# Four gathers of every fourth slab leave out 1, 2, 4 and 8 rows, which SyncE brings

**Trace summary.** How to read it: one execution, slowest core, us unless ns; L and a number is a source line. 1 busy time by engine, 2 the same in 40 slices (tenths; PEclk the granted TensorE clock), 3 DMA queues, 4 the chain that set the end, 5 groups by cost and what they waited for, 6 DMA issues and landing times. The chain is left out here.

```text
span 14858.3 us, 164325 instructions
## 1 busy us (share of the span) xinstructions
PE 9556.1 (64%) x34164; PEld 6797.1 (46%) x34164; DVE 7536.8 (51%) x15604; ACT 4929.1 (33%) x11020; POOL 9147.5 (62%) x9725
## 2 busy tenths in 40 slices
PE   3666666666666476777777777746565555655556
PEld 2454444444444254455555555534444444444444
DVE  3344334343343354455555555536666666666666
ACT  2232222222222233333333333324333333333333
POOL 6646666666666546666666666654666666666665
PEclk9999999999999555555555555555555555555555
DMA  3111111111111211122222222211122222222222
GB/s 80 39 33 39 40 41 40 41 40 41 40 40 40 52 36 42 43 45 47 46 46 45 47 46 47 45 43 33 42 44 43 44 43 44 43 44 44 44 44 47
DMA packets 580838, 647.56 MB, mean 44 GB/s; under 512 B 411208, under 2 KB 411689, under 8 KB 579722
## 3 DMA queue, kind: packets, MB, share of 16 engines
q0 software_dynamic: 309504, 476.02, 15.3%
q1 hardware_dynamic: 219142, 139.69, 3.8%
q10 hardware_dynamic: 51712, 27.54, 0.7%
HBM read 604.68 MB, written 39.43 MB: 43 GB/s over the span
## 5 line engine op out<-in xcount | busy, mean ns | idle before, releaser
L1305 PE MATMUL ps_pre<-w_e,conv_hid 97*128 97x96 f32 x12896 | 3273.5, 433 | 2165.7 <-DVE conv_part L600 1491.4
L1305 PEld LDWEIGHTS ps_pre<-w_e,conv_hid 97*128 97x128 f32 x12896 | 2878.5, 327 | 2909.6 <-issue 2471.4
L1305 PE MATMUL ps_pre<-last_w_q,last_hid 128*128 128x96 f32 x6448 | 1628.1, 432 | 1605.3 <-issue 959.0
L1305 PEld LDWEIGHTS ps_pre<-last_w_q,last_hid 128*128 128x128 f32 x6448 | 1440.1, 327 | 1992.7 <-issue 1638.8
L264 POOL DMA_INDIRECT early_got<-h_rows,early_idx x1612 | 1520.5, 943 | 1044.3 <-issue 482.5
L264 POOL DMA_INDIRECT early_got<-p_rows,early_idx x1612 | 1520.4, 943 | 1021.3 <-issue 476.0
L264 POOL DMA_INDIRECT early_got<-in_x_rows,early_idx x1612 | 1524.1, 946 | 962.3 <-issue 434.9
L264 POOL DMA_INDIRECT last_got<-p_rows,early_idx x1612 | 1520.7, 943 | 884.9 <-issue 432.4
L264 POOL DMA_INDIRECT conv_got<-h_rows,early_idx x1612 | 1520.6, 943 | 871.8 <-issue 446.6
L582 ACT ACTIVATE conv_part<-ps_pre 128x384 bf16<-128x384 f32 x1736 | 815.9, 470 | 3740.1 <-DVE ps_pre L641 2448.7
L264 POOL DMA_INDIRECT conv_got<-in_x_rows,early_idx x1612 | 1520.6, 943 | 855.3 <-issue 453.1
(11 more groups left out here) (255 smaller groups left out, 10578.2 us busy)
## 6 DMA issues: line engine op xcount, KB each, us to landing
conv_row<-ea_parts SPq DMA_DIRECT2D x372, 84.5 KB
last_row<-ea_parts SPq DMA_DIRECT2D x372, 84.5 KB
early_got<-in_x_rows,early_idx POOLq DMA_INDIRECT x1612
conv_got<-in_x_rows,early_idx POOLq DMA_INDIRECT x1612
early_got<-h_rows,early_idx POOLq DMA_INDIRECT x1612
conv_got<-h_rows,early_idx POOLq DMA_INDIRECT x1612
early_got<-p_rows,early_idx POOLq DMA_INDIRECT x1612
last_got<-p_rows,early_idx POOLq DMA_INDIRECT x1612
```

The costliest lines, as they stand in the source:

```text
L1305: mm = pe.matmul(ps["pre"][q % 2][:, t * C:(t + 1) * C], hid[q % 2][0:P if last else C1, t * P:(t + 1) * P], w_q[j % U][:, c * C:(c + 1) * ...
```

**Old kernel.**

- measured time, median of 3: 14854.4 us (14852.81 to 14859.97)
- the profiled execution: its time, its span: 14860.17 us, 14858.3 us
- GpSimd busy: 9147.5 us, 62%
- TensorE matmuls busy: 9556.1 us, 64%
- VectorE busy: 7536.8 us, 51%
- ScalarE busy: 4929.1 us, 33%
- DMA: 647.56 MB, mean 44 GB/s
- granted TensorE clock, 100 to 5000 us: 0.99
- granted TensorE clock, 5600 to 9600 us and 10200 to 14200 us: 0.50

**Reference program.**

```python
def _gine_conv(x, src, dst, e, W1, b1, W2, b2):
    msg = relu(x[src] + e)
    agg = segment_sum(msg, dst, num_segments=x.shape[0])
    h = x + agg
    h = relu(h @ W1 + b1)
    return relu(h @ W2 + b2)

# layer 0
e = relu(edge_weight1 @ W_l0 + b_l0) @ W_l1 + b_l1
h = relu(_gine_conv(x, src, dst, e, W00, b00, W01, b01))
h = relu(_gine_conv(h, src, dst, e, W10, b10, W11, b11))
x = layernorm(x + h)
# layer 1, _mlp = relu(linear), then normalised over the rows
node_feat = _mlp(x, W_node, b_node, g_node, beta_node)
edge_feat = _mlp(edge_attr_4, W_edge, b_edge, g_edge, beta_edge)
message = _mlp(concatenate([x[src], x[dst], edge_feat]), W_msg, b_msg, g_msg, beta_msg)
x = layernorm(x + segment_sum(message, dst) + node_feat)
```

**Patch.** In slab 3 of each iteration, tiles 20 to 23 (chunk 5) are gathered without their last 1, 2, 4 and 8 rows. In every iteration SyncE loads the 15 indices of these rows into one partition with four small transfers, reads them into registers, and issues 15 transfers of one row each from the table in DRAM. VectorE waits for these rows too before it adds chunk 5 of slab 3. This holds in all three passes.

```diff
+REST_J, REST_C = V - 1, 5
+REST = {CH * REST_C + i: 1 << i for i in range(CH)}
...
-        def gather(gp, table, to, index, t, sem):
-            gp.indirect_dma_start(to[:, t * C:(t + 1) * C], None, table, bass.IndirectOffsetOnAxis(index[:, t:t + 1], 0)).then_inc(sem, 16)
+        def gather(gp, table, to, index, t, sem, rows=P):
+            gp.indirect_dma_start(to[0:rows, t * C:(t + 1) * C], None, table, bass.IndirectOffsetOnAxis(index[0:rows, t:t + 1], 0)).then_inc(sem, 16)
...
+                    def rest_load(k):
+
+                        for i, (t, n) in enumerate(REST.items()):
+                            sp.dma_start(rest_idx[0:1, i * 8:i * 8 + n], a["src_t"][bass.ds(k * V + REST_J, 1), P - n:P, t],
+                                         allow_slow_non_contiguous=True).then_inc(s["restidx"], 16)
+
+                    def rest_rows(k):
+                        sp.wait_ge(s["restidx"], 16 * CH * (k + 1))
+                        if not opening(k):
+                            sp.wait_ge(s["add"], Q * k)
+                        sp.nop(nofuse=True)
+                        for i, (t, n) in enumerate(REST.items()):
+                            _, nodes = nc.values_load_multi_w_load_instructions(
+                                rest_idx[0:1, i * 8:i * 8 + n], engines=(mybir.EngineType.SP,), min_val=0, max_val=NPAD - 1,
+                                skip_runtime_bounds_check_because="src holds node numbers")
+                            for h, node in enumerate(nodes):
+                                sp.dma_start(got[REST_J][P - n + h:P - n + h + 1, t * C:(t + 1) * C],
+                                             table[bass.ds(node, 1), :]).then_inc(s["rest"], 16)
...
                             next_idx(k, j, final)
                             slab_rows(k, j)
+                            if j == 0:
+                                rest_load(k)
+                            if j == 2:
+                                rest_rows(k)
...
-                                    gather(gp, table, got[j], idx[j], t, s[f"got{j}{g}"])
+                                    gather(gp, table, got[j], idx[j], t, s[f"got{j}{g}"],
+                                           P - (REST.get(t, 0) if j == REST_J else 0))
...
+                        if j == REST_J and c == REST_C:
+                            v.wait_ge(s["rest"], 16 * sum(REST.values()) * (k + 1))
                         add_gathered(v, j, q, q % 2, Q * k + q)
```

More of the change, by code:

```diff
@@ L438, in edge_pass @@
                 msg = [sb(f"{name}_msg{i}", [P, CH * C], F32, st) for i in range(2)] if last else None
+                rest_idx = sb(f"{name}_rest_idx", [1, CH * 8], I32, st)
                 part = [sb(f"{name}_part{i}", [P, 3 * CH * C1], BF16, st) for i in range(NB)]
```

**Outcome.** Slower: a run takes 0.59% more time than it did.

The kernel became slower: 14950.25 us (14931.42 to 14961.27, 8 runs) against 14863.1 us for the kernel before on the same chips (14852.81 to 14873.33, 8 runs), a ratio of 1.0059 with a 95% interval of 1.0048 to 1.0070. That is 87 us, or 0.94 us for each of the 93 iterations. The profiled execution has a span of 14944.3 us.

What follows compares the result with a forecast made beforehand. The prediction took GpSimd's gathers and the chain behind them as the bound. It added 140 us for late-landing gathers to 14854.4 us, giving 14994 us; predicted 14990 us, range 14820 to 15250 us.

Steps and rivals of the forecast that it cites:

- 140 us for gathers that land late: Slab 3's four short gathers: 325 us over 93 iterations if all is paid, perhaps half won back by GpSimd's spare time.
- SyncE's rows are some 5 us, off the path: 15 one-row transfers per iteration on SyncE at about 0.32 us each, early in the iteration, VectorE's wait met long before.
- Late landing of the short gathers moves the end: Chunk 5 of slab 3: 127 rows on one engine would take 3.7 us, 3.5 us longer, paid at least in part.
- the reading of the stall: Before the add at 8011.36: VectorE idle 5.60 us for a gather, GpSimd's next gather 1.93 us late.
- GpSimd's time follows the rows, 0.11 us less per iteration at best: GpSimd's gathers: 15 of 13,312 rows fewer per iteration save at most 0.11 us, 10 us over 93 iterations.
- GpSimd's gathers and the chain behind them set the pace: Where the change acts: 26 gathers fill 32.3 us of a first-pass slab's 39.5 us, the rest going in stalls.

**Why the forecast had the right side, and where its steps failed.**

**The side and the range.** The forecast was slower, 14990 us, 0.9% more, with a range of 14820 to 15250 us. The kernel took 14950.25 us, slower by 0.59% (0.48% to 0.70%). The side and the range held by luck: the mechanism was the wrong one. The forecast added 140 us for gathers that land late, which cost nothing that can be seen, and nothing for SyncE's work, which costs the whole loss.

**The main cause.** It is SyncE's new work, which the forecast had put off the path at a price of nothing. With the gathers whole and only SyncE's part left (four index loads, the reads of 15 indices into registers and 15 one-row transfers per iteration, writing a tile that nothing reads), the kernel took 14962.19 us against 14866.5 us before, 0.68% more (0.51% to 0.84%). How this divides is open. The four index loads alone cost 0.33% (0.20% to 0.46%) and the 15 transfers alone 0.18% (0.08% to 0.28%), both no larger than what mere shifts in order do to this kernel (up to 0.35%), and no run had the register reads alone. Sixty transfers per iteration cost 0.83% (0.66% to 1.00%), one transfer of 15 rows 0.07% with an interval that contains nothing. So many small transfers do cost, while VectorE's wait and the bytes cost nothing that can be measured.

**"SyncE's rows are some 5 us, off the path."** The size failed: 15 rows took 14.54 us in the stretch looked at and 8.3 to 20.7 us over all iterations. The forecast's 0.32 us was the time of the transfer instruction alone. That instruction took 0.23 us in the kernel after, and the loads into registers and the work on the addresses came on top. That SyncE has the time was right: the rows come 62 us or more before VectorE needs them, and its other loads aren't late. That it is therefore free was the step that failed. VectorE, TensorE and ScalarE show the same busy times as before, so the loss lies in their waits.

**"Late landing of the short gathers moves the end."** Failed. With only the four short gathers in place the kernel took 14824.22 us against 14866.5 us, 0.28% faster (0.19% to 0.38%). The rows of the 127-row gather do land late, 2.5 us after its instruction ended instead of 1.2, and the instruction itself took 2.55 us instead of 0.94: 2.9 us later in all, where the forecast had estimated 3.5. But in only 2 of 2604 adds before, and 19 after, were the gathered rows the last thing VectorE waited for. The step that failed is the reading of the stall: an add that had waited 5.60 us "for a DMA" was taken for an add that waited for its rows. The releaser is inferred. In this very stall, before the add at 8011.36, the rows had landed by 8003.8 and the product had ended at 8006.36, by the profile, but TensorE's count for it came at 8011.27. GpSimd, whose next gather was 1.93 us late, waited for the same count.

**"GpSimd's time follows the rows, 0.11 us less per iteration at best."** Failed in sign: it rose by 2.11 us per iteration, 196.6 us in all. The forecast had no row for a gather of fewer rows. 127, 126, 124, 120 and 112 rows take 2.55, 0.98, 1.31, 0.99 and about 0.92 us. The Trainium skill (DMA: Bandwidth & Descriptors, Why a DMA increments its semaphore by 16 and not by 1) says that a transfer goes over the largest number of engines, up to 16, that divides the row count, with an exception for some direct copies from GpSimd. By that rule, an estimate, the five counts go over 1, 14, 4, 15 and 16 engines. The traces agree in so far as the counts with 1 and 4 engines are the long ones, 2.55 and 1.31 us, and only 112 rows take no longer than 128. Over which engines the packets went isn't recorded.

**"GpSimd's gathers and the chain behind them set the pace."** Failed for the gathers. Fillers of 1.97 us in 310 slabs raised GpSimd's busy time to 9765.2 us, and the ratio was 0.9997 (0.9988 to 1.0007). GpSimd's 62% busy time, with 0.30 us between gathers, had looked like a limit; its waits simply got shorter. What does set the pace isn't shown in full: of the 4027 us that VectorE stood idle before its adds of gathered rows, 2475 us came after the product had ended by the profile, waiting for TensorE's count.

**Does the sum close?** SyncE's part (+0.68%) and the short gathers (-0.28%) add up to +0.40%, with the change at +0.59%. The intervals meet. More can't be asked: cutting the four gathers to 112 rows, which adds work nowhere, made the kernel 0.18% slower (0.08% to 0.27%), and 1.97 us of filler on GpSimd per iteration made it 0.35% faster (0.21% to 0.49%). Effects of that size come from mere shifts in order.

**What stays open.** VectorE's idle time behind a product that had already ended was 2475 us before, 2723 us with SyncE's part alone and 2834 us after. That suggests longer holds of TensorE's counts under SyncE's work, but doesn't show it: with the short gathers alone it was 2555 us and with the filler on GpSimd 2531 us, also above before, and both kernels were faster. What holds the counts, and how SyncE's work delays the other engines, isn't shown. In the trace before there are 881 moments at which two or more counts of TensorE came within 0.12 us of one another, one of them over 1.0 us after its product's end. 90% of them came at least 1.0 us after the last gather instruction that had ended by then, a state that makes 35% of the time. That links the holds to GpSimd's gathers, but no run took the gathers away.

**What to carry to other kernels.**

A queue or an engine with time to spare isn't free to load: four index loads, 15 indices read into registers and 15 one-row transfers per iteration of some 157 us, on a SyncE with time to spare, cost 0.68%, more than the 10 us that the rows taken from GpSimd could have been worth. Fifteen rows from fixed places in one transfer cost nothing that can be measured. Before a stall is put down to a DMA, look whether the transfer had landed and when the count of the other engine came. Don't cut an indirect gather to a row count like 127 or 124, as its instruction gets longer (2.55 and 1.31 us for 0.94); 112 is harmless to GpSimd's time. When a part of the work is taken out of a kernel to measure the rest, look in the trace whether the rest is still there: here the register reads vanished with the transfers that used them. And before a difference of 0.3% is given a cause, find out what a change without a cost does: here up to 0.35%.

**What the runs showed that was not expected.**

- TensorE's semaphore counts can come over 6 us after the end that the profile shows, several within 0.11 us, while VectorE stands idle. Of the 4027 us that VectorE stood idle before its adds, 2475 us lie more than 0.57 us behind the end of the product.
- Leaving out one row of 128 makes a gather 2.7 times as long on GpSimd (2.55 us for 0.94 us). Leaving out four makes it 1.31 us; leaving out two, 0.98 us.
- 1.97 us of useless work per iteration on GpSimd made the kernel 0.35% faster (0.21% to 0.49%), and the same in over three times as many places changed nothing.
